# A fused Flamingo block: norm ring of four, output product in halves, expert additions in pairs, and another order of loads and engine lists

### What does this kernel compute?

```python
def _gqa(q, k, v):
    scores = jnp.einsum('bsghd,btgd->bghst', q, k) / np.sqrt(q.shape[-1])
    return jnp.einsum('bghst,btgd->bsghd', jax.nn.softmax(scores, axis=-1), v)

def _div_clamp_fp8(x, scale):
    y = jnp.clip(x / scale, -448.0, 448.0).astype(jnp.bfloat16).astype(jnp.float32)
    return _fp8_roundtrip(y)
...
def _expert_ffn(x, w1, wg, w2):
    return jax.nn.silu(x @ w1) * (x @ wg) @ w2
...
# setup: x (16, 64, 256), context (16, 64, 256); wq, wqx (2048, 256), wk, wv (1024, 256), w_kv_x (2048, 256), wproj (256, 4096)
# experts: W1, Wg, W2 (7, 256, 256), a shared expert (256, 256) each, top 3 of 7
```

### What does the change do?

- The sums of squares and their powers of the pass have a ring of four places in place of two.
- The output product of a tile is issued in two halves, each behind the fp8 values of its own eight heads; the low-precision values of a half are overwritten behind the same half of the earlier tile.
- The experts' last product and its additions to `x_res` are joined by pairs of token tiles in place of all four.
- One of the fp8 roundings of the front (tokens of the first half for the cross pass) moves to the head of the pass (`early_tokens`); a one-element exponent (`ready_exponent`) is added there.
- Loads of the front and of the pass, and the lists of all engines, stand in another order.

The core of the diff:

```diff
         e, s = self.UNITS[n]
         w_hi, w_lo = self.w_hi[e % self.SETS][2], self.w_lo[e % self.SETS][2]
         pe.wait_ge(self.q["hlo_done"], n * KT + KT)
-        if n > 0:
-            pe.wait_ge(self.q["x_done"], n * ST)
         for j in range(ST):
+            if n > 0 and j % 2 == 0:
+                pe.wait_ge(self.q["x_done"], (n - 1) * ST + j + 2)
             out = self.out[j // 2][:, (j % 2) * E:(j % 2 + 1) * E]
             for f in range(KT):
                 hi, lo = self.h_hi[n % 2][:, f, j * P:(j + 1) * P], self.h_lo[n % 2][:, f, j * P:(j + 1) * P]
                 self.nc.tensor.matmul(out, hi, w_hi[:, f, :], start=f == 0, stop=False)
                 self.nc.tensor.matmul(out, hi, w_lo[:, f, :], start=False, stop=False)
                 last = self.nc.tensor.matmul(out, lo, w_hi[:, f, :], start=False, stop=f == KT - 1)
-        last.then_inc(self.q["y_done"], 1)
+            if j % 2 == 1:
+                last.then_inc(self.q["y_done"], 1)
...
     def add(self, dve, n):
         e, s = self.UNITS[n]
-        dve.wait_ge(self.q["y_done"], n + 1)
         for j in range(ST):
+            if j % 2 == 0:
+                dve.wait_ge(self.q["y_done"], 2 * n + j // 2 + 1)
             row = s * ST + j
             tile = self.k["x"][:, row, :]
             self.nc.vector.scalar_tensor_tensor(tile, self.out[j // 2][:, (j % 2) * E:(j % 2 + 1) * E], self.we[:, row, e:e + 1], tile,
...
             source = t["x"].rearrange("(n p) e -> p n e", p=P)
             sp.dma_start(k['x'][:, 0:ST, :], source[:, 0:ST, :]).then_inc(x_loaded[0], 16)
-            weights.load(sp, t, 0)
-            weights.load(sp, t, 1)
-            sp.dma_start(mask[:], t['mask'].rearrange('(n p) s -> p n s', p=P)).then_inc(q['v_loaded'], 16)
+            sp.dma_start(k['x'][:, ST:TILES, :], source[:, ST:TILES, :]).then_inc(x_loaded[1], 16)
             for dst, src in ((lw, 'L1_ln_w'), (lb, 'L1_ln_b')):
                 sp.dma_start(dst[:], t[src]).then_inc(q['ln_loaded'], 16)
             for n, src in enumerate(('g_xattn', 'g_ffn')):
...
                 sp.dma_start(dst[:], t[src].rearrange('(c p) f -> p c f', p=P)).then_inc(q['qk_loaded'], 16)
             for dst, src in ((bq, 'L0_bq'), (bk, 'L0_bk')):
                 sp.dma_start(dst[:], t[src]).then_inc(q['qk_loaded'], 16)
+            weights.load(sp, t, 0)
+            sp.dma_start(mask[:], t['mask'].rearrange('(n p) s -> p n s', p=P)).then_inc(q['v_loaded'], 16)
+            for n, src in enumerate(('L1_q_in_scale', 'L1_k_in_scale', 'L1_v_in_scale', 'L1_qx_in_scale')):
+                sp.dma_start(ins[:, n * KT:(n + 1) * KT], t[src]).then_inc(q['ln_loaded'], 16)
+            sp.dma_start(w_ctx[:, 2], t['L1_wkvxT'][:, 2 * CH:3 * CH].rearrange('(c p) f -> p c f', p=P)).then_inc(q[f'wctx_loaded{2}'], 16)
             sp.dma_start(wv[:], t['L0_WvT'].rearrange('(c p) f -> p c f', p=P)).then_inc(q['v_loaded'], 16)
+            weights.load(sp, t, 1)
+            sp.dma_start(w_ctx[:, 0], t['L1_wkvxT'][:, 0 * CH:1 * CH].rearrange('(c p) f -> p c f', p=P)).then_inc(q[f'wctx_loaded{0}'], 16)
+            sp.dma_start(lnw[:], t['L0_lnw'].rearrange('(o n) -> o n', o=1).broadcast_to([P, INNER])).then_inc(q['lnw_loaded'], 16)
             sp.dma_start(bv[:], t['L0_bv'].rearrange('(o n) -> o n', o=1).broadcast_to([P, E])).then_inc(q['v_loaded'], 16)
-            weights.load(sp, t, 2)
-            sp.dma_start(k['x'][:, ST:TILES, :], source[:, ST:TILES, :]).then_inc(x_loaded[1], 16)
             tern.on_sync(sp, t)
             weights.load_small(sp, t)
-            for n, src in enumerate(('L1_q_in_scale', 'L1_k_in_scale', 'L1_v_in_scale', 'L1_qx_in_scale')):
-                sp.dma_start(ins[:, n * KT:(n + 1) * KT], t[src]).then_inc(q['ln_loaded'], 16)
+            weights.load(sp, t, 2)
+            sp.dma_start(ctxT[:], t['ctxT'].rearrange('(c p) n -> p c n', p=P)).then_inc(q['ctx_loaded'], 16)
             weights.load(sp, t, 3)
+            sp.dma_start(w_ctx[:, 3], t['L1_wkvxT'][:, 3 * CH:4 * CH].rearrange('(c p) f -> p c f', p=P)).then_inc(q[f'wctx_loaded{3}'], 16)
             sp.dma_start(w_ctx[:, 1], t['L1_wkvxT'][:, 1 * CH:2 * CH].rearrange('(c p) f -> p c f', p=P)).then_inc(q[f'wctx_loaded{1}'], 16)
-            sp.dma_start(w_ctx[:, 2], t['L1_wkvxT'][:, 2 * CH:3 * CH].rearrange('(c p) f -> p c f', p=P)).then_inc(q[f'wctx_loaded{2}'], 16)
-            sp.dma_start(w_ctx[:, 0], t['L1_wkvxT'][:, 0 * CH:1 * CH].rearrange('(c p) f -> p c f', p=P)).then_inc(q[f'wctx_loaded{0}'], 16)
             for n in range(4, len(weights.kinds)):
                 weights.load(sp, t, n)
-            sp.dma_start(ctxT[:], t['ctxT'].rearrange('(c p) n -> p c n', p=P)).then_inc(q['ctx_loaded'], 16)
-            sp.dma_start(w_ctx[:, 3], t['L1_wkvxT'][:, 3 * CH:4 * CH].rearrange('(c p) f -> p c f', p=P)).then_inc(q[f'wctx_loaded{3}'], 16)
-            sp.dma_start(lnw[:], t['L0_lnw'].rearrange('(o n) -> o n', o=1).broadcast_to([P, INNER])).then_inc(q['lnw_loaded'], 16)
...
             dve.wait_ge(x_loaded[0], 16)
             ln.moments(dve, 0)
             ln.apply(dve, 0, lambda j: an[:, 0, j, :])
-            weights.mean(dve, 0)
-            weights.mean(dve, 1)
-            weights.mean(dve, 2)
             dve.wait_ge(x_loaded[1], 16)
             ln.moments(dve, 1)
+            weights.mean(dve, 0)
             ln.apply(dve, 1, lambda j: an[:, 1, j, :])
+            weights.mean(dve, 1)
             dve.wait_ge(q['v_loaded'], 48)
             less_max(0)
             keep_values(0)
             divide(0)
+            add_attention(0)
+            ln.moments(dve, 2)
             dve.wait_ge(q['gate_made'], 1)
             weights.scale(dve)
-            add_attention(0)
-            ln.moments(dve, 2)
-            weights.mean(dve, 3)
             ln.apply(dve, 2, lambda j: xn[:, 0, j, :])
             largest(0)
-            context_mean(0)
             token_scales(0)
             tern.means(dve)
-            round_tokens(0)
+            weights.low(dve, 0)
+            product_scales(0)
             less_max(1)
             keep_values(1)
+            round_tokens(0)
+            tern.clip(dve, 0)
             divide(1)
-            weights.low(dve, 0)
+            tern.clip(dve, 1)
             add_attention(1)
-            product_scales(0)
-            tern.clip(dve, 0)
-            tern.clip(dve, 1)
             ln.moments(dve, 3)
             hidden(0, 0)
             ln.apply(dve, 3, lambda j: xn[:, 1, j, :])
             hidden(0, 1)
...
             round_two(0)
             add_ffn(1)
             ln.moments(dve, 5, twice=True)
             round_two(2)
             ln.apply(dve, 5, lambda j: qn[:, 1, j, :])
             round_two(4)
-            round_two(6)
...
-                A.activation(yb[:, u % RING, :], lnT[s][:, w % KT, :], ACT.Copy, scale=inv[:, w:w + 1]).then_inc(q["over_done"], 1)
+                out = yb[:, u % RING, :] if w < 3 * KT else k["xq"][:, 3, w % KT, s * N:(s + 1) * N]
+                A.activation(out, lnT[s][:, w % KT, :], ACT.Copy, scale=inv[:, w:w + 1]).then_inc(q["over_done"], 1)
...
         NN, NV, NP = 6, 2, 4
+        NORMS = 4
...
-        ve, rs, qn = sb("ve", [P, 2, 4]), sb("rs", [P, 2, 4]), sb("qn", [P, 2, CH])
+        ve, rs, qn = sb("ve", [P, NORMS, 4]), sb("rs", [P, NORMS, 4]), sb("qn", [P, 2, CH])
...
-            at = measured(n, i) - 2
+            at = measured(n, i) - NORMS
...
+                own_out.load(sp, t, 2)
                 ctx.load(sp, t, 0)
+                own_out.load(sp, t, 3)
                 ctx.load_small(sp, t)
                 moe.load_gates(sp, t)
-                own_out.load(sp, t, 2)
-                own_out.load(sp, t, 3)
                 for e in range(TILES):
...
+                    if n == TILES:
+                        pool.wait_ge(q["early_done"], 1)
...
                     if n > 0:
-                        pool.wait_ge(q["y_done"], n)
+                        pool.wait_ge(q["yh_done"], n * 2 + h - 1)
                     G.tensor_tensor(cat[:, h].rearrange("p h (b s) -> p b h s", b=2), yb[:, h, :].rearrange("p (b h s) -> p b h s", b=2, s=SEQ),
                                     kb[:, h, :].rearrange("p (b h s) -> p b h s", b=2, s=SEQ), ALU.subtract).then_inc(q["cat_done"], 1)
...
                 def sums(n, i):
                     at = measured(n, i)
                     dve.wait_ge(q["sq_done"], at + 1)
-                    if at >= 2:
-                        dve.wait_ge(q["rs_done"], at - 1)
-                    V.tensor_reduce(ve[:, at % 2, :], sq[:, at % 2], AX.X, ALU.add).then_inc(q["ve_done"], 1)
+                    if at >= NORMS:
+                        dve.wait_ge(q["rs_done"], at - NORMS + 1)
+                    V.tensor_reduce(ve[:, at % NORMS, :], sq[:, at % 2], AX.X, ALU.add).then_inc(q["ve_done"], 1)
...
+                def early_tokens():
+                    y, power_ = k["xq"][:, 3, :, 0:ST * P], kb[:, 1, :].rearrange("p (c n) -> p c n", c=KT)
```

(253 more changed lines are left out.)

184 lines of the change are left out of this document (73 added, 111 removed).

### What does the profiler show before the change?

One profiled execution on the slowest core, in us unless ns is written; L12 is line 12 of the kernel. 1 busy time (PEld: TensorE's weight loads), 2 busy tenths in 40 slices (PEclk: granted clock), 3 DMA queues, 4 the chain that ended last, 5 costly groups with the idle time before them and its releaser, 6 DMA issues.

```text
span 654.6 us, 10621 instructions
## 1 busy us (share of the span) xinstructions
PE 584.4 (89%) x3738; PEld 473.4 (72%) x3738; DVE 498.1 (76%) x929; ACT 370.2 (57%) x668; POOL 364.7 (56%) x299
## 2 busy tenths in 40 slices
PE   3999779939859999999989899999999899999995
PEld 1663325625548888888878788888888788888884
DVE  4697999786699898998978889999997946333332
ACT  1558657747576766676666656666565235433220
POOL 4102484015367677768678867666767634855321
PEclk9999999969869999999998999999999999999998
DMA  7892122024232121031093042222110100310001
GB/s 223 261 328 85 45 80 97 34 80 126 93 112 92 34 98 55 11 130 34 21 361 100 19 129 65 83 81 80 45 56 20 31 0 15 116 45 3 2 1 64
DMA packets 44563, 54.86 MB, mean 84 GB/s; under 512 B 8416, under 2 KB 30816, under 8 KB 44512
## 3 DMA queue, kind: packets, MB, share of 16 engines
q1 hardware_dynamic: 44512, 54.20, 25.4%
HBM read 41.60 MB, written 12.58 MB: 83 GB/s over the span
## 4 chain that ended last, share of the span: by engine, by line
PE 47%; POOL 10%; DVE 8%; issue 6%; ACT 3%; DMA 2%; SPq 1%; DVEq 0%; POOLq 0%; ACTq 0%
PE g_proj L2281 8%; PE g_proj L2196 6%; PE g_scores L2237 4%; POOL g_cat L1627 4%; PE g_turn L2226 3%; PE g_op L2263 3%; POOL g_rs L1608 3%; PE g_op L474 2%; PE g_op L476 2%; PE g_op L475 2%; PE g_proj L459 2%; PE g_proj L461 2%; PE g_proj L460 2%; DMA x_praw<-in_L_wprojT 1%; POOL g_krs L1613 1%
## 5 line engine op out<-in xcount | busy, mean ns | idle before, releaser
L1608 POOL TENSOR_TENSOR g_rs<-g_ve,neg_half 128x4 f32<-128x4 f32 x80 | 84.4, 1072 | 48.6 <-DVE g_ve L1718 48.3
L2196 PE MATMUL g_proj<-w_hi,g_xqc 128*128 128x512 f32 x192 | 85.5, 445 | 15.6 <-ACT g_qn L1986 6.7
L1627 POOL TENSOR_TENSOR g_cat<-g_yb,g_kb 128x1024 fp32r<-128x1024 bf16 x32 | 70.8, 2221 | 38.6 <-DVE g_yb L1775 38.6
L2196 PE MATMUL g_proj<-w_lo,g_xqc 128*128 128x512 f32 x192 | 77.7, 405 | 0.0
L502 POOL TENSOR_TENSOR m_h_lo<-m_h,m_h_hi 128x512 fp32r<-128x512 f32 x32 | 41.4, 1295 | 57.8 <-ACT m_h_hi L489 57.8
L1960 ACT ACTIVATE g_sq<-g_proj 128x512 f32<-128x512 f32 x80 | 47.6, 597 | 45.1 <-PE g_proj L2196 43.7
L1718 DVE TENSOR_REDUCE g_ve<-g_sq 128x4 f32<-128x516 f32 x80 | 54.5, 682 | 18.2 <-ACT g_sq L1960 17.1
L2237 PEld LDWEIGHTS g_scores<-g_qkT 128*128 128x128 f32 x512 | 60.7, 194 | 4.8 <-issue 3.2
L2237 PE MATMUL g_scores<-g_qkT 128*128 128x64 f32 x512 | 62.5, 276 | 1.7 <-ACT g_qkT L1994 0.9
L2226 PE MATMUL g_turn<-ident,g_qn 128*128 128x128 f32 x384 | 58.9, 277 | 3.4 <-ACT g_qn L1986 1.8
L2226 PEld LDWEIGHTS g_turn<-ident,g_qn 128*128 128x128 f32 x384 | 46.1, 143 | 16.9 <-ACT g_qn L1986 4.3
(11 more groups left out here) (240 smaller groups left out, 1674.9 us busy)
## 6 DMA issues: line engine op xcount, KB each, us to landing
kvx_rows<-f_kept SPq DMA_DIRECT2D x24, 256.0 KB, 2.4
g_ksq<-kvx_rows SPq DMA_DIRECT2D x8, 512.0 KB, 4.7
g_kraw<-kvx_rows SPq DMA_DIRECT2D x16, 256.0 KB, 3.7
g_v<-kvx_rows SPq DMA_DIRECT2D x8, 512.0 KB, 5.0
m_raw<-in_L_W SPq DMA_DIRECT2D x16, 256.0 KB, 3.1
c_raw<-in_L_wqT SPq DMA_DIRECT2D x4, 512.0 KB, 6.4
f_w_ctx<-in_L_wkvxT SPq DMA_DIRECT2D x4, 512.0 KB, 7.8
x_raw<-in_L_wqxT SPq DMA_DIRECT2D x4, 512.0 KB, 4.4
```

Source lines behind the costliest of these rows:

```text
L1608: G.tensor_tensor(rs[:, at % 2, :], ve[:, at % 2, :], k["half"][:, 0:4], ALU.pow).then_inc(q["rs_done"], 1)
L1627: G.tensor_tensor(cat[:, h].rearrange("p h (b s) -> p b h s", b=2), yb[:, h, :].rearrange("p (b h s) -> p b h s", b=2, s=SEQ), kb[:, h, :] ...
L2196: last = T.matmul(bank(n, i)[:], xqc[:, n % 2, view * KT + c_, :], w[:, c_, :], start=c_ == 0 and part == 0, stop=c_ == KT - 1 and part == 1)
```

### How fast was the old version?

| | |
|---|---|
| median of 3 runs | 659.01 us (652.65 to 659.51) |
| the profiled execution: time, span | 656.35 us, 654.6 us |
| busy share of the span | PE 89%, PEld 72%, DVE 76%, ACT 57%, POOL 56% |
| mean granted TensorE clock | 0.969 |
| own tiles 2 to 5: from one output product to the next | 21.8 us |
| cross tiles: the same | 19.0 us |
| from 560 to 640 us (experts): PE busy | 80.0 us |

### Did it help?

Change in run time: -2.9%.

The changed kernel takes 638.18 us (median of 4 runs, 637.83 to 638.61), the kernel before 657.16 us (4 runs, 652.65 to 659.51). The ratio is 0.971, 95% interval 0.967 to 0.975: 19.0 us faster. The scatter goes with TensorE's granted clock: in the 14 runs of the kernel before that go with the first experiments, the quickest (652.77 us) had a mean granted clock of 0.971 and the longest (660.06 us) 0.961, and over the 14 the correlation of time and clock is -0.85. The changed kernel had 0.974 to 0.976.

What follows compares the result with a forecast made beforehand. It took DVE as the busy engine in the front and PE as busy nearly all the time in the steady pass and experts. Terms of 3, 2, 4, 1, 3 and 1.5 us sum to 14.5: 659 - 14.5 = 644.5, predicted 645 us, 633 to 657.

Steps and rivals of the forecast that it cites:

- Front: Front, 60 to 120 us: 3 us from DVE's 5.0 us wait for query weights, 2 us from the rounding moved out.
- a rounding of 2 us: End of the front: five passes at 0.44 us or more each leave, giving 2 us, and return where DVE is idle.
- Head of the pass: Head of the pass: output weight's load issued first in its queue, 4 us; PE's scaled-chunk wait shrinks, 1 us beyond that.
- The forecast's last 1 us: PE's first wait for a scaled query chunk, 6.7 us, shrinks with the earlier load and the ring of four: 1 us.
- Own steps: Own tiles: first half of the output product no longer needs the second fp8 values; 3 us of 3.5 us waits.
- the wait for transposed probabilities stays: Eight tiles, cross list: PE's 6.7 us wait stays, since transpose and product still stand side by side.
- Tail: End: four additions take 1.67 us between the last two expert products; half leave the chain, twice: 1.5 us.
- The strongest way to the other side: Reordered front starves DVE and PE by over 5 us, new 1 us stalls in 15 pass steps: 667 us; slower, chance 0.07.

### Why the prediction had the time and the side right, and its front wrong

The prediction was 645 us, within 633 to 657, from a sum of 14.5 us; the kernel takes 638.18 us, 19.0 us under the kernel before. The main cause is that TensorE, which is busy for 89% of the old span and bounds the pass and the experts, lost waits in many places: its idle time fell from 70.2 to 53.6 us in the traces, 16.6 of the 18.5 us between the two profiled spans. Structure gave about a third of the gain, order the rest. With the ring, the halves and the pairs put into the kernel before, and all its lists left, the time fell by 6.9 us (649.5 against 656.4 us; 3.6 to 7.7 us by the 95% interval). With the whole change the pass and the experts, from the first scores to the end, took 464.0 in place of 479.2 us in the traces, and 4.3 us more came from the head of the pass. The front was worth nothing. That the time fell inside the range is in part luck: 5 us of the 14.5 never came, and 8.0 us came from places that the sum left out.

- **Front, 5 us forecast, none measured: the step that failed.** The prediction took DVE's 5.0 us wait for the query weights and a rounding of 2 us out of the front, and counted 5 us in all. The wait did go (0.4 us left), and the pass still began 1.0 us later (145.1 in place of 144.1 us). With the old front put back under the new pass the kernel took 637.97 us, the same. Two things took the gain. First, the wait ended work that wasn't on the chain there: TensorE was still making layer 0's first scores, and DVE waited 7.2 us for those, where it had waited 1.8 us; its first use of them is at 25.66 us, and was at 24.97 us. In sum DVE idles 29.2 us ahead of the pass, and idled 27.8 us before. Second, DVE and GpSimd get in each other's way. For each DVE record of the front from 57 us on, its duration is set against the 20th percentile of the same operation, tiles and shapes in the fronts of four kernels (the one before, the changed one, the changed one with the old front, and the changed one with GpSimd's multiplications cut), and what is over by more than 0.1 us is summed. DVE instructions were lengthened by 12.9 us before, 12.9 us with the old front, and 15.6 us now: 2.7 us more, against 3.3 us of records for the rounding that left. That these lengthenings are on the path that sets the end was shown by cutting eight GpSimd multiplications of 128 x 1,024 to 4 columns: they fell from 21.0 to 3.3 us in all, DVE's lengthening from 15.6 to 1.6 us, and the kernel from 638.18 to 626.29 us, while the others' waits for GpSimd in that stretch stayed at 1.6 us. That the 2.7 us more of them ate the rounding's gain, rather than another cause, is argued from these sums; the kernel before was not run with the same cut. The Trainium skill, SBUF — State Buffer, section "Who interferes with whom", says that DVE and GpSimd share a pair of ports which one of them holds for a whole instruction while the other is blocked, that tensor_scalar can be such an instruction and that tensor_reduce on trn2 never is. The trace agrees: a tensor_scalar of 0.17 us took 1.84 us and ended with GpSimd's instruction, and the reduce of 1.20 us did not change beside the same work.
- **Head of the pass, 5 us forecast, 4.3 measured: right in sum, mis-shared.** The forecast gave 4 us to the output weight's earlier load. With only the five loads at the head of the pass in their old order the kernel took 640.65 us, so they are worth 2.5 us; the other 1.8 of the 4.3 us come from the lists. The forecast's last 1 us, from TensorE's 6.7 us wait for a scaled query chunk and from the ring of four, did not come: that wait lay behind the first scores, a new one of 4.8 us stands there, and that stretch took 34.9 in place of 34.5 us. With a ring of two the changed kernel took 637.48 us, so the ring gives nothing.
- **Own steps, 3 us forecast, 3.6 measured: right.** A step goes from one output product of a tile with its own keys to the next. TensorE's wait for fp8 values fell from 3.5 to 0.4 us, and the mean step from 21.8 to 21.1 us. Ring, halves and pairs in the kernel before give it without any new list (105.9 us for five steps, from 109.0, and that wait gone); the pairs of additions without the rest leave the wait at 3.5 us, and the ring gives nothing under the new lists, so the halves of the output product do it.
- **Turn, cross steps and head of the experts, nothing forecast, 8.0 us measured: left out of the sum.** The forecast took the pass for bound by TensorE and looked only at the longest waits. The turn to the cross tiles (from the sixth output product to the end of the eighth) shrank from 49.7 to 46.7 us, eight cross steps from 152.1 to 149.2 us and the way to the last expert projection from 118.0 to 115.9 us. Neither the structure alone (50.6, 152.6 and 119.5 us), nor the ring, nor the front, nor the order of the loads at the head of the pass accounts for it, so by exclusion it is the order of the engines' lists in the pass and the experts; which move does what was not tried. In the turn the traces show what was lost before, and it is the clock. TensorE's idle time there hardly changed (3.7 and 3.3 us). But before, it idled 1.84 us for a scaled chunk, and from 341.1 to 347.9 us its granted clock was at the lower level; in the changed kernel the longest gap is 1.57 us, and the clock stays at 2.4 GHz. The turn before and after (PE busy, PEld, DVE, ACT, POOL, then the granted clock):

```profile
318.90:368.90 50.00, 46.24 (x342) 41.56 (x343) 41.11 (x67) 32.54 (x60) 37.29 (x28) 0.93 0.48 164
```

```profile
312.40:359.40 47.00, 43.70 (x347) 38.95 (x347) 41.16 (x66) 31.98 (x60) 37.59 (x30) 1.00 0.52 174
```

The other kernels agree: under the old lists the clock was at the lower level in the turn for 10.2 us with the pairs of additions alone and for 6.8 us with ring, halves and pairs, and the turn took 51.7 and 50.6 us; with a ring of two under the new lists it was there for 3.4 us, and it took 47.2 us; in the other kernels with the new lists it never fell there, and the turn took 46.6 to 46.7 us. In the cross steps TensorE's idle time fell from 7.0 to 5.6 us. At the head of the experts one cause is in the trace: a transpose moved behind a pair of projections, and TensorE's wait for its normed tokens fell from 2.6 to 0.6 us, which is nearly the whole of the 2.1 us. The forecast that the wait for transposed probabilities stays was right: 6.7 and 5.5 us.
- **Tail, 1.5 us forecast, 4.0 measured: right mechanism, mis-sized.** Four additions of 1.67 us stood between the last two expert products. Pairs alone made the stretch from the last projection to the end 11.9 us long, from 15.9, and the kernel 4.9 us faster (ratio 0.9925, 0.989 to 0.996). The idle 1.84 us and the half of the last additions (0.8 us) make some 2.7 us of it; the rest is the clock. The windows of the last product, with its idle time ahead in the kernel before (PE busy, PEld, DVE, ACT, POOL, then the granted clock), before and after:

```profile
642.38:648.85 6.47, 4.59 (x24) 4.42 (x24) 1.66 (x5) 0.00 (x0) 0.00 (x0) 0.74 0.24 81
```

```profile
627.87:631.01 3.14, 3.13 (x25) 2.93 (x24) 1.75 (x4) 0.00 (x0) 0.00 (x0) 1.00 0.41 139
```

The first window holds the gap of 1.84 us too. Over the product's own 4.6 us the mean granted clock was 0.63 (a mixture of the levels 1.2 and 2.4 GHz); without the gap the product took 3.1 us, at the full 2.4 GHz.

The strongest way to the other side that the prediction named, later loads starving the front and new stalls of 1 us in each step, did not come: the value loads come later, but no wait for a load stands out, and the steps got shorter.

### What carries over to other kernels?

Before a wait is counted as a gain, ask whether its engine is on the chain in that stretch, and whether what then runs earlier will stand beside GpSimd: small DVE instructions beside a GpSimd instruction of 2.4 us cost 1.5 to 1.7 us each, and only their lengthened records show it. Measure the lengthening against the same instruction in a run where it is free, since within one kernel most of its records may be lengthened. Split a product and its consumer into halves where each waits for the whole of the other; at the end of this kernel it paid twice, since TensorE also kept its clock. Where a kernel's time scatters from run to run, lay the granted clock beside the time before looking elsewhere: behind the old lists TensorE was busy 2.5 us longer in the turn and 1.5 us longer in the last product, for the same matmuls. Loads on the chain go first in their queue, ahead of small ones at 0.43 us each.

### What was unexpected of the hardware?

- A DVE tensor_scalar on 8 columns of fp32 took 1.84 us in place of 0.17 us beside a GpSimd multiplication, and the sum of such lengthenings in the front was 15.6 us; GpSimd, 58% busy in all, set back an engine that waited for it only 0.9 us from 57 us to the start of the pass.
- After 80 us of unbroken work, an idle gap of TensorE of 1.84 us was followed by a fall of its clock within the next product: its matmul records went from 0.28 to 0.41 us some 0.8 us after the work had begun again. In the kernels whose additions go in pairs the gap is gone, and so is the fall.
- The length of a gap alone doesn't tell whether the clock falls: behind gaps of 0.7 us in the own steps it fell twice with pairs alone and never in the trace of the kernel before; behind a gap of 1.49 us in the turn it fell with a ring of two, and behind one of 1.57 us in the changed kernel it did not.
